# Feed-forward norm of a local-attention stack: the root squared on ScalarE, the product with the variance written back into PSUM, the scaled centred tensor made by one VectorE operation

## The chip, the cores and the metric

One Trainium2 chip runs the same program on its 8 cores, each core on its own sequence of 256 tokens, with no traffic between cores. The metric is the device time of one execution, in microseconds, which is that of the slowest core. The profile is of one execution, and the views below are of its slowest core, core 2.

## The reference, cut to what matters

The model is four levels. Levels 1 and 2 are alike in their second branch: a stack of `DEPTH` layers (2 in level 1, 6 in level 2) of local attention and a gated feed-forward part. The change is in the norm ahead of that feed-forward part:

```python
for each layer:
    h = shift_token(x)                       # half the features come from the token before
    q, k, v = split(h @ wqkv); q, k = l2norm(q)*qs, l2norm(k)*ksc; rotary; local attention
    x = x + o @ wo
    h = shift_token(x)
    mu  = h.mean(-1, keepdims=True)
    var = h.var(-1, keepdims=True)
    h = (h - mu) / jnp.sqrt(var + 1e-05) * lg + lb      # <- the feed-forward norm
    a, g = split(h @ w1 + b1)
    x = x + (a * gelu(g)) @ w2 + b2
```

With `y` a first estimate of `1/sqrt(var+eps)`, the kernel takes one Newton step, `y * (3 - (var+eps)*y*y) / 2`, folded into the scaling of the centred tensor.

## The kernel before, in words

Features lie on the 128 partitions, tokens on the free axis. Levels run one after another: level 0 (`level0`), level 1 and level 2 (both `local_stack`, line 500), level 3 (`level3`). In `local_stack` the work is cut into stages: a stage is one layer for one tile of 128 tokens, so level 1 has 4 stages (heads 8, one unit of eight heads per stage) and level 2 has 12 (heads 16, two units, a and b, per stage). So the feed-forward norm runs 16 times.

The order of the work is written out by hand in two tables, `TWO_UNITS` (line 421, level 2) and `ONE_UNIT` (line 460, level 1). Each tick of a table names, for each engine, tasks and whose they are: `:a` and `:b` are the units of the running stage, `:p` belongs to the stage before, `:pa` and `:pb` to its units. So the feed-forward norm of one stage (`:p`) runs in the middle of the attention of the next. Each engine goes through its list strictly in order; semaphores alone tie the engines together. Between ticks each engine also does pieces of a second branch of the level (a delta rule in level 1, a causal attention in level 2).

The steps of the norm are, in order: `centre` (PE, subtracts the mean, into PSUM), `norm_square` (ACT squares it), `var` (PE, the variance into PSUM, the tensor `narrow_product`), `norm_scale` (ACT: Ln, then Exp with scale -0.5, gives `rstd`), `gain` (DVE: centred times the layer's gain times -0.5, from PSUM to SBUF as `gained`), `norm_rough` (POOL: `gained` times `rstd`, as `rough`), and `norm` (DVE, line 1105): `newton_step` (line 186) makes `rstd*rstd` (line 188) and then `(var+eps)*rstd*rstd` (line 190) in the SBUF tensor `norm_step`; line 1111 makes `(norm_step - 3) * rough`, line 1114 adds the layer's bias and releases `normed`. Behind `normed` stand the six matmuls of `gate` (PE, line 775), then `up`, `gelu`, `hidden`, `down`.

Around the norm in a level-2 stage: POOL does `unit_q:b`, `norm_rough:p`, `unit_k:b` in this order (lines 981, 989, 981). ACT does `norm_scale:p` (lines 946, 948), then a table load for gelu (line 958), then `keep_q:b` (line 903), `keep_k:b` (line 911) and `gelu:p` (line 953). PE does `scores:a` (lines 711, 718), `turn_q:b` (line 678), `gate:p` (line 775), `turn_k:b` (line 678), `up:p` (line 783), `scores:b`. DVE does `refine:b`, `norm:p`, then a reduction of the second branch (line 1813), `less_top:a` (lines 1073, 1078) and `hidden:p` (line 1121).

Of the kernel before, what the change touches and what calls it, by code (L numbers as in the profile page):

```python
# [20 lines left out]
ACT = mybir.ActivationFunctionType  # L21
AX = mybir.AxisListType

P = 128
# [37 lines left out]
class Stage:  # L62
# [20 lines left out]
    def sem(self, name):  # L83
        if name not in self.sems:
            self.sems[name] = self.ctx.enter_context(self.nc.semaphore(f"{self.tag}_{name}"))
        return self.sems[name]
# [99 lines left out]
def newton_step(dve, y, x, eps, product, done, first, guard=ALU.add):  # L186

    dve.tensor_tensor(product, y, y, ALU.mult).then_inc(done, 1)
    dve.wait_ge(done, first + 1)
    dve.scalar_tensor_tensor(product, x, eps, product, guard, ALU.mult).then_inc(done, 1)  # L190
    dve.wait_ge(done, first + 2)
# [218 lines left out]
def paced(first, rate, until, later):  # L410

    def ended(tick):
# [24 lines left out]
     "gpsimd": "unit_k:a add_k:b"},  # L437
    {"tensor": "turn_k:a var:p",
     "scalar": "unit_scale:b keep_k:a norm_scale:p",
     "vector": "norms_q:b gain:p",  # L440
     "gpsimd": ""},
    {"tensor": "",
     "scalar": "",
     "vector": "refine:b norm:p",
     "gpsimd": "unit_q:b norm_rough:p"},
    {"tensor": "",
     "scalar": "gelu_set:p keep_q:b keep_k:b gelu:p",
     "vector": "",
# [20 lines left out]
    {"tensor": "v:a out:p",  # L469
     "scalar": "keep_v:a",  # L470
     "vector": "rotate_k:a refine:a after_attention:p unit_q:a",
     "gpsimd": "unit_k:a norm_rough:p"},
    {"tensor": "centre:p turn_q:a var:p",
     "scalar": "",
     "vector": "",
# [4 lines left out]
     "gpsimd": ""},  # L480
    {"tensor": "scores:a",
     "scalar": "",
     "vector": "gain:p norm:p less_top:a hidden:p",
     "gpsimd": ""},
    {"tensor": "gate:p up:p probs:a",
     "scalar": "norm_scale:p gelu_set:p gelu:p",
# [13 lines left out]
def local_stack(core, level, depth, heads, window, side):  # L500
# [17 lines left out]
    NIC = HIDDEN // P  # L518
# [6 lines left out]

    WIDE, TURN, SCORES, OUT = 0, 2, 3, 5
    SPARE = 4 * (DH + 1)
    OF_STAGE = ("out", "centre", "var", "gate", "up", "down", "after_attention", "norm_square", "norm_scale", "gain",
                "norm_rough", "norm", "gelu_set", "gelu", "exp_set", "hidden", "after_mlp")

    def tasks(s, tick, engine):

        of = {"a": s * U, "b": s * U + 1, "pa": (s - 1) * U, "pb": s * U - 1, "p": s - 1}
        found = [(kind, of[who]) for kind, who in (entry.split(":") for entry in tick[engine].split())]
        return [(kind, i) for kind, i in found if 0 <= i < (S if kind in OF_STAGE else N)]

# [30 lines left out]
    with Stage(core) as st:  # L567
        sem = st.sem
# [8 lines left out]
        wcols = st.sb("cols", [P, 2, 9])  # L577
# [20 lines left out]
        oT = st.sb("oT", [P, 2, 4 * U, P])  # L598
        nsq = st.sb("nsq", [P, P])

        gained = st.sb("gained", [P, P])
        rough = st.sb("rough", [P, P])
        rstd = st.sb("rstd", [P, P])
        norm_step = st.sb("norm_step", [P, P])
        rn_step = st.sb("rn_step", [P, 16])
        floor = st.sb("floor", [P, 2])
        hn = st.sb("hn", [P, P])
# [6 lines left out]
        narrow_product = psum[:, OUT, SPARE:SPARE + P]  # L614
        centred = psum[:, OUT + 1, SPARE:SPARE + P]
# [249 lines left out]
        def scalar(act):  # L865
# [78 lines left out]
            def norm_scale(s):  # L944
                act.wait_ge(sem("var"), s + 1)
                act.activation(rstd[:, :], narrow_product, ACT.Ln, bias=core.c["small"][:, 0:1]).then_inc(sem("norm_ln"), 1)
                act.wait_ge(sem("norm_ln"), s + 1)
                act.activation(rstd[:, :], rstd[:, :], ACT.Exp, scale=-0.5).then_inc(sem("rstd"), 1)

            def gelu(s):  # L950
                act.wait_ge(sem("gate"), s + 1)
                for ic in range(NIC):
                    act.activation(gel[:, ic, :], wide_bank("gate", s)[:, cols(ic, P)], ACT.Gelu,
                                   bias=wcols[:, (s // 2) % 2, NIC + ic:NIC + ic + 1]).then_inc(sem("gelu"), 1)
# [14 lines left out]
        def add(engine, u, kind):  # L969

            engine.wait_ge(sem(("q_rotated", "k_rotated")[kind]), u + 1)
            engine.tensor_tensor(cs[:, kind, u % 3, :], cs[:, kind, u % 3, :], sn[:, kind, u % 2, :],  # L972
                                 ALU.add).then_inc(sem(("q_sum", "k_sum")[kind]), 1)

        def unit(engine, u, kind):

            engine.wait_ge(sem("refined"), REFINED * (u + 1))
            engine.wait_ge(sem(("q_sum", "k_sum")[kind]), u + 1)
            if u >= 2:
                engine.wait_ge(sem("turned"), turn(("turn_q", "turn_k")[kind], u - 2))  # L980
            engine.tensor_tensor(qn[:, kind, u % 2, :].rearrange("p (h d) -> p h d", h=8),  # L981
                                 cs[:, kind, u % 3, :].rearrange("p (h d) -> p h d", h=8),
                                 over(rn[:, u % 2, 8 * kind:8 * kind + 8], [1, 8], [0, DH]),
                                 ALU.mult).then_inc(sem(("q_unit", "k_unit")[kind]), 1)

        def norm_rough(engine, s):
            engine.wait_ge(sem("gained"), s + 1)
            engine.wait_ge(sem("rstd"), s + 1)
            engine.tensor_tensor(rough[:, :], gained[:, :], rstd[:, :], ALU.mult).then_inc(sem("rough"), 1)

        def rotary_work(engine):

            return {"norm_rough": lambda s: norm_rough(engine, s),
                    "add_q": lambda u: add(engine, u, 0), "add_k": lambda u: add(engine, u, 1),
                    "unit_q": lambda u: unit(engine, u, 0), "unit_k": lambda u: unit(engine, u, 1)}

        def gpsimd(pool):
# [7 lines left out]
        def vector(dve):  # L1005
# [44 lines left out]
            def norms(u, kind):  # L1050

                summed = sem(("q_", "k_")[kind] + "summed")
                at = ss[:, u % 2, 8 * kind:8 * kind + 8]
                dve.wait_ge(sem(("q_squared", "k_squared")[kind]), u + 1)
                if u >= 2:
                    dve.wait_ge(sem("refined"), REFINED * (u - 1))
                dve.tensor_reduce(at, sq[:, kind, :].rearrange("p (h d) -> p h d", h=8), AX.X, ALU.add).then_inc(summed, 1)  # L1057
# [38 lines left out]
                    last = dve.tensor_tensor(ym[rows, at], ya[rows, at], narrow_product[rows, :], ALU.add)  # L1096
                last.then_inc(sem("mid"), 1)

            def gain(s):

                dve.wait_ge(sem("norm_squared"), s + 1)
                dve.tensor_scalar(gained[:, :], centred, wcols[:, (s // 2) % 2, 2 * NIC + 1:2 * NIC + 2], -0.5, ALU.mult,
                                  ALU.mult).then_inc(sem("gained"), 1)

            def norm(s):

                dve.wait_ge(sem("rstd"), s + 1)
                newton_step(dve, rstd[:, :], narrow_product, core.c["small"][:, 0:1], norm_step[:, :], sem("norm_step"),
                            2 * s)
                dve.wait_ge(sem("rough"), s + 1)  # L1110
                dve.scalar_tensor_tensor(hn[:, :], norm_step[:, :], -3.0, rough[:, :], ALU.add,
                                         ALU.mult).then_inc(sem("normed"), 1)
                dve.wait_ge(sem("normed"), 2 * s + 1)
                dve.tensor_scalar(hn[:, :], hn[:, :], wcols[:, (s // 2) % 2, 2 * NIC + 2:2 * NIC + 3], None,  # L1114
                                  ALU.add).then_inc(sem("normed"), 1)

            def hidden(s):
# [25 lines left out]
            for layer in range(min(2, depth)):  # L1143
                tables(layer)
            work = {"rotate_q": lambda u: rotate(u, 0), "rotate_k": lambda u: rotate(u, 1),
                    "norms_q": lambda u: norms(u, 0), "norms_k": lambda u: norms(u, 1), "refine": refine,
                    "less_top": less_top, "normal": normal, "after_attention": after_attention, "gain": gain, "norm": norm,
                    "hidden": hidden, "after_mlp": after_mlp}
            return run(dve, "vector", work | rotary_work(dve))

        def total(dve):
# [4 lines left out]
        with st.block() as block:  # L1156
            @block.tensor
            def _(pe):
                interleave(tensor(pe), beside["tensor"](pe), beside["pace"])

            @block.vector
            def _(dve):
                interleave(vector(dve), beside["vector"](dve), beside["pace"])
                if beside["done"]:
                    dve.wait_ge(*beside["done"])
                total(dve)

            @block.gpsimd
            def _(pool):
                interleave(gpsimd(pool), beside["gpsimd"](pool), beside["pace"])  # L1170

            @block.scalar
            def _(act):
                interleave(scalar(act), beside["scalar"](act), beside["pace"])

            block.sync(sync)
# [1516 lines left out]
def program(nc, dram, out):  # L2693
    with ExitStack() as ctx:
        core = Core(nc, ctx, dram)
        core.rel_pitch = 17 * 384
        core.rel_d = nc.dram_tensor("rel_d", (TILES, P * core.rel_pitch), F32, kind="Internal").ap()
        level0(core)
        local_stack(core, "l1", 2, 8, 64, delta_rule)
        core.early.close()  # L2700
        local_stack(core, "l2", 6, 16, 32, causal_attention)
        level3(core, out)
# [17 lines left out]
```

## Time and profile before

| what | value |
|---|---|
| time, median of 3 runs | 612.0 us (610.25 to 615.48) |
| the profiled execution's own time | 615.67 us |
| its span on the slowest core (core 2) | 613.9 us |
| spans of the other cores | 600.5 to 612.7 us |
| busy share of the span, core 2 | PE 80%, DVE 67%, ACT 51%, POOL 31% |

The span is from the first to the last instruction of the core; the 1.8 us beside it lie around the program. In a timeline row the first number is the start in us from the span's start, the second the duration in us, then engine, line, operation, what it writes and reads, shapes, count; in brackets stands how long the engine had been idle before it and what ended that. Rows of one engine may overlap by some hundredths of a microsecond, since the next instruction starts while the last one drains.

### The profile page before, as it was taken

Reading aid. Unit: us, or ns where it says so; the run is one execution under the profiler, and the core shown is the slowest. Engines: PE = TensorE matmul, PEld = TensorE weight load, DVE = VectorE, ACT = ScalarE, POOL = GpSimd, SP = SyncE. Lnnn points to the kernel's source line nnn. Section 1 sums busy time; section 2 is a strip of 40 time slices with the busy share of each in tenths; the row PEclk is TensorE's granted clock in tenths of the full one; section 3 lists DMA queues with packets and bytes.
Section 4 is the critical chain, followed back from the end, with each engine's and each line's share of the span. In section 5 each row is a group of like instructions: output and inputs, shape, how many; then the busy total and the mean of one; then the engine's idle time right before and its main releaser. Section 6 shows DMA issues by size and latency. Waiting matters only on the chain. (4 is left out here: it accounts for less than half of the span.)

```text
span 613.9 us, 14718 instructions; the slowest of 8 cores (600.5 to 613.9 us)
## 1 busy us (share of the span) xinstructions
PE 493.6 (80%) x5794; PEld 342.6 (56%) x5794; DVE 411.7 (67%) x908; ACT 312.7 (51%) x655; POOL 191.2 (31%) x184
## 2 busy tenths in 40 slices
PE   4796467887645799898898999999998765699996
PEld 2695145665421457666566556556556642466874
DVE  2665656776464467887887877876877337946673
ACT  3453223653522366766766767768666334153432
POOL 0440313122001432623614524424425025402330
PEclk9999668998967689999999999999999757799998
DMA  8900420000033600151133133124001007177700
GB/s 235 280 9 7 144 90 19 1 10 18 3 83 117 195 21 19 28 173 51 28 114 110 28 92 132 29 63 160 21 10 36 3 17 188 51 210 218 205 3 9
DMA packets 29267, 49.58 MB, mean 81 GB/s; under 512 B 4752, under 2 KB 22032, under 8 KB 28304
## 3 DMA queue, kind: packets, MB, share of 16 engines
q1 hardware_dynamic: 28928, 48.52, 26.8%
q8 instruction: 46, 0.75, 0.5%
q14 instruction: 21, 0.17, 0.1%
q10 hardware_dynamic: 272, 0.13, 0.1%
HBM read 35.82 MB, written 6.42 MB: 69 GB/s over the span
## 5 line engine op out<-in xcount | busy, mean ns | idle before, releaser
L972 POOL TENSOR_TENSOR s_cs<-s_cs,s_sn 128x512 f32<-128x512 f32 x56 | 70.6, 1270 | 190.6 <-DVE s_sn L1046 190.6
L688 PE MATMUL psum<-s_wqkv,s_ya 128*128 128x512 f32 x168 | 94.2, 662 | 19.7 <-DMA s_wqkv<-in_l_wqkv 16.3
L981 POOL TENSOR_TENSOR s_qn<-s_cs,s_rn 128x512 f32<-128x512 f32 x52 | 54.6, 1051 | 33.5 <-DVE s_rn L1064 33.3
L870 ACT ACTIVATE s_sq<-psum 128x512 f32<-128x512 f32 x56 | 33.4, 597 | 57.6 <-PE psum L688 57.1
L1042 DVE TENSOR_TENSOR s_cs<-psum,s_tab 128x512 f32<-128x512 f32 x56 | 38.5, 687 | 25.3 <-ACT s_sq L870 25.2
L688 PEld LDWEIGHTS psum<-s_wqkv,s_ya 128*128 128x128 f32 x168 | 27.9, 203 | 47.7 <-DVE s_sn L1046 23.5
L678 PE MATMUL psum<-pack_first,s_qn 128*128 128x128 f32 x224 | 38.3, 297 | 10.7 <-DVE s_qn L981 5.7
L958 ACT ACT_TABLE_LOAD x32 | 41.1, 1283 | 0.6
L926 ACT ACTIVATE s_va<-psum 64x256 f32<-64x256 f32 x96 | 36.3, 378 | 8.6 <-PE psum L688 7.4
L1057 DVE TENSOR_REDUCE s_ss<-s_sq 128x8 f32<-128x512 f32 x56 | 36.9, 680 | 4.3 <-ACT s_sq L870 3.9
L1046 DVE TENSOR_TENSOR s_sn<-psum,s_tab 128x512 f32<-128x512 f32 x56 | 38.1, 680 | 0.0
L1915 POOL TENSOR_TENSOR s_expert_weights_low<-s_expert_weights,s_expert_weights_high 128x512 fp32r<-128x512 f32 (+1 forms) x17 | 25.9, 1543 | 36.1 <-ACT s_expert_weights_high L1909 36.1
L678 PEld LDWEIGHTS psum<-pack_first,s_qn 128*128 128x128 f32 x224 | 26.9, 151 | 17.2 <-DVE s_qn L981 7.3
L755 PEld LDWEIGHTS psum<-s_oT,s_wo 128*128 128x128 f32 x224 | 28.8, 201 | 8.7 <-issue 6.7
L2214 PE MATMUL psum<-s_rS,s_qv 128*128 128x384 f32 x64 | 26.8, 518 | 7.5 <-DVE s_raw L2471 5.6
L2422 POOL TENSOR_TENSOR s_sp<-s_sp,s_mx 128x1024 f32<-128x1024 f32 x8 | 15.1, 1893 | 54.5 <-DVE s_mx L2448 54.5
L775 PE MATMUL psum<-s_hn,s_w 128*128 128x128 f32 x96 | 17.1, 321 | 17.0 <-DVE s_hn L1114 17.0
L1947 PE MATMUL psum<-s_expert_x_high,s_expert_weights_low 128*128 128x256 f32 x84 | 30.1, 359 | 0.4 <-DVE s_expert_hid L2044 0.4
L755 PE MATMUL psum<-s_oT,s_wo 128*128 128x128 f32 x224 | 29.3, 285 | 1.4 <-ACT s_oT L937 1.4
L739 PEld LDWEIGHTS psum<-s_vb,s_prT 64*32 64x32 f32 (+1 forms) x832 | 21.0, 111 | 16.3 <-ACT s_prT L896 14.3
L911 ACT ACTIVATE s_kT<-psum 128x512 f32<-128x512 f32 x28 | 16.5, 589 | 26.1 <-PE psum L678 26.1
L718 PE MATMUL psum<-s_kT,s_qT 64*32 64x64 f32 (+1 forms) x1664 | 27.4, 240 | 0.9 <-ACT s_kT L911 0.9
(397 smaller groups left out, 1198.3 us busy)
## 6 DMA issues: line engine op xcount, KB each, us to landing
s_wqkv<-in_l_wqkv SPq DMA_DIRECT2D x6, 1536.0 KB, 11.5
rel_d<-s_raw SPq DMA_DIRECT2D x8, 768.0 KB, 4.5
s_vb<-s_va SPq DMA_DIRECT2D x72, 65.0 KB, 2.1
s_rel<-rel_d SPq DMA_DIRECT2D x8, 512.0 KB, 5.6
s_w<-in_l_w SPq DMA_DIRECT2D x8, 384.0 KB, 11.0
s_wo<-in_l_wo SPq DMA_DIRECT2D x6, 512.0 KB, 11.0
s_expert_weights<-in_l_wg SPq DMA_DIRECT2D x8, 192.0 KB, 5.8
s_expert_weights<-in_l_wu SPq DMA_DIRECT2D x8, 192.0 KB, 5.6
```

The lines of the kernel that those rows point to most:

```text
L678: mm = pe.transpose(psum[:, TURN, cols(j, P)], src(j), ident[:, :])
L688: pe.matmul(wide_bank(kind, u), ya[:, tile(s)], wqkv[:, (s // 2) % 2, cols(i * U + g, BANK)], start=True, stop=True).then_inc(sem(done), 1)
L755: mm = pe.matmul(narrow_product, wo[:, (s // 2) % 2, i, :], oT[:, s % 2, i, :], start=(i == 0), stop=(i == 4 * U - 1), skip_group_check=True)
L870: act.activation(sq[:, kind, :], wide_bank(("q", "k")[kind], u), ACT.Square).then_inc(sem(("q_squared", "k_squared")[kind]), 1)
L926: last = act.activation(va[DH * e:DH * e + DH, r, :].rearrange("p (c j d) -> p c j d", c=2, j=4)[:, c, :, 0:DH], src[DH * c:DH * c + DH, : ...
L958: return lambda s: act.preload_act_table_set(name)
L972: engine.tensor_tensor(cs[:, kind, u % 3, :], cs[:, kind, u % 3, :], sn[:, kind, u % 2, :], ALU.add).then_inc(sem(("q_sum", "k_sum")[kind] ...
L981: engine.tensor_tensor(qn[:, kind, u % 2, :].rearrange("p (h d) -> p h d", h=8), cs[:, kind, u % 3, :].rearrange("p (h d) -> p h d", h=8), ...
L1042: dve.tensor_tensor(cs[:, kind, u % 3, :].rearrange("p (h d) -> p h d", h=8), x, over(tab[:, layer % 2, t, 2 * kind, :], [0, 8], [1, DH]), ...
L1046: dve.tensor_tensor(y.rearrange("p h (f d) -> p h f d", f=2), swapped, over(tab[:, layer % 2, t, 2 * kind + 1, :], [0, 8], [hd, 2], [1, hd ...
L1057: dve.tensor_reduce(at, sq[:, kind, :].rearrange("p (h d) -> p h d", h=8), AX.X, ALU.add).then_inc(summed, 1)
L1947: mm = pe.matmul(at, part[:, j, i, cols(ic, P)], x[:, :], start=(n == 0), stop=(n == len(terms) - 1), skip_group_check=True)
```

## The change

The steps on POOL and DVE ahead of `norm` go. ACT, after `rstd`, also squares it into a new SBUF tensor `inverse`. DVE's `norm` first makes `rough` itself by one operation from the centred tensor in PSUM (gain and `rstd` in one go), then multiplies the variance in place: `narrow_product` in PSUM is read and overwritten with `(var+eps)*inverse`. The next step reads that product from PSUM instead of from SBUF, and the factor -0.5 moves into the last step. Five VectorE operations, two ScalarE activations and one GpSimd operation per norm become four, three and none. Of the table entries below, the first two are of `TWO_UNITS`, the next two of `ONE_UNIT`.

```diff
-     "vector": "norms_q:b gain:p",
+     "vector": "norms_q:b",
...
-     "gpsimd": "unit_q:b norm_rough:p"},
+     "gpsimd": "unit_q:b"},
...
-     "gpsimd": "unit_k:a norm_rough:p"},
+     "gpsimd": "unit_k:a"},
...
-     "vector": "gain:p norm:p less_top:a hidden:p",
+     "vector": "norm:p less_top:a hidden:p",
...
                 act.activation(rstd[:, :], rstd[:, :], ACT.Exp, scale=-0.5).then_inc(sem("rstd"), 1)
+                act.wait_ge(sem("rstd"), s + 1)
+                act.activation(inverse[:, :], rstd[:, :], ACT.Square).then_inc(sem("inverse_var"), 1)
...
-        def norm_rough(engine, s):
-            engine.wait_ge(sem("gained"), s + 1)
-            engine.wait_ge(sem("rstd"), s + 1)
-            engine.tensor_tensor(rough[:, :], gained[:, :], rstd[:, :], ALU.mult).then_inc(sem("rough"), 1)
...
-            def gain(s):
-                dve.wait_ge(sem("norm_squared"), s + 1)
-                dve.tensor_scalar(gained[:, :], centred, wcols[:, (s // 2) % 2, 2 * NIC + 1:2 * NIC + 2], -0.5, ALU.mult,
-                                  ALU.mult).then_inc(sem("gained"), 1)
...
             def norm(s):
                 dve.wait_ge(sem("rstd"), s + 1)
-                newton_step(dve, rstd[:, :], narrow_product, core.c["small"][:, 0:1], norm_step[:, :], sem("norm_step"),
-                            2 * s)
+                dve.scalar_tensor_tensor(rough[:, :], centred, wcols[:, (s // 2) % 2, 2 * NIC + 1:2 * NIC + 2], rstd[:, :],
+                                         ALU.mult, ALU.mult).then_inc(sem("rough"), 1)
+                dve.wait_ge(sem("inverse_var"), s + 1)
+                dve.scalar_tensor_tensor(narrow_product, narrow_product, core.c["small"][:, 0:1], inverse[:, :], ALU.add,
+                                         ALU.mult).then_inc(sem("norm_step"), 1)
+                dve.wait_ge(sem("norm_step"), s + 1)
                 dve.wait_ge(sem("rough"), s + 1)
-                dve.scalar_tensor_tensor(hn[:, :], norm_step[:, :], -3.0, rough[:, :], ALU.add,
+                dve.scalar_tensor_tensor(hn[:, :], narrow_product, -3.0, rough[:, :], ALU.add,
                                          ALU.mult).then_inc(sem("normed"), 1)
                 dve.wait_ge(sem("normed"), 2 * s + 1)
-                dve.tensor_scalar(hn[:, :], hn[:, :], wcols[:, (s // 2) % 2, 2 * NIC + 2:2 * NIC + 3], None,
+                dve.tensor_scalar(hn[:, :], hn[:, :], -0.5, wcols[:, (s // 2) % 2, 2 * NIC + 2:2 * NIC + 3], ALU.mult,
                                   ALU.add).then_inc(sem("normed"), 1)
```

## Rows read from the trace of the kernel before

**Rows 1.** The page, first part: busy us, share of the span, instructions of each engine.

```profile
PE 493.6 (80%) x5794; PEld 342.6 (56%) x5794; DVE 411.7 (67%) x908; ACT 312.7 (51%) x655; POOL 191.2 (31%) x184
```

**Rows 2.** Busy us by stretch: length, five engines, granted clock, DMA share, GB/s.

```profile
232.00:470.00 238.00, 220.98 (x3601) 144.01 (x3601) 188.72 (x403) 165.83 (x359) 95.18 (x91) 1.00 0.23 69
```

**Rows 3.** Waits of PE, 232 to 490 us: total us, times, longest us.

```profile
PE psum L775 <- DVE s_hn L1114: 12.2, 11, 1.3
PE psum L762 <- DVE s_ym L1096: 3.4, 10, 0.6
```

**Rows 4.** Timeline of DVE in one stage of level 2.

```profile
304.40 0.78 DVE L188 TENSOR_TENSOR s_norm_step<-s_rstd 128x128 f32<-128x128 f32 x1 [0.49 <-ACT s_rstd L948]
305.21 0.35 DVE L190 SCALAR_TENSOR_TENSOR s_norm_step<-psum,pack_first,s_norm_step 128x128 f32<-128x128 f32 x1
305.60 1.04 DVE L1111 SCALAR_TENSOR_TENSOR s_hn<-s_norm_step,s_rough 128x128 f32<-128x128 f32 x1
306.67 0.28 DVE L1114 TENSOR_SCALAR s_hn<-s_hn,s_cols 128x128 f32<-128x128 f32 x1
...
308.19 0.69 DVE L1078 TENSOR_TENSOR s_sp<-psum,s_mx 128x512 f32<-128x512 f32 x1
```

**Rows 5.** Timeline of POOL in the same stage.

```profile
303.99 1.04 POOL L981 TENSOR_TENSOR s_qn<-s_cs,s_rn 128x512 f32<-128x512 f32 x1 [1.33 <-DVE s_rn L1064]
304.99 0.50 POOL L989 TENSOR_TENSOR s_rough<-s_gained,s_rstd 128x128 f32<-128x128 f32 x1
305.45 1.04 POOL L981 TENSOR_TENSOR s_qn<-s_cs,s_rn 128x512 f32<-128x512 f32 x1
```

**Rows 6.** Timeline of PE in the same stage.

```profile
305.15 0.66 PE L678 MATMUL psum<-pack_first,s_qn 128*128 128x128 f32 x4
307.01 0.94 PE L775 MATMUL psum<-s_hn,s_w 128*128 128x128 f32 x6 [1.21 <-DVE s_hn L1114]
307.79 0.60 PE L678 MATMUL psum<-pack_first,s_qn 128*128 128x128 f32 x4
```

**Rows 7.** Timeline of ACT in the same stage.

```profile
304.05 0.31 ACT L948 ACTIVATE s_rstd<-s_rstd 128x128 f32<-128x128 f32 x1
304.38 1.28 ACT L958 ACT_TABLE_LOAD   x1
305.84 0.60 ACT L903 ACTIVATE s_qT<-psum 128x512 f32<-128x512 f32 x1 [0.18 <-PE psum L678]
```

**Rows 8.** By tile: all 16 norms; ns min/median/max, first and last start us.

```profile
L188 DVE TENSOR_TENSOR s_norm_step<-s_rstd x16: 292/778/781, 109.6 to 493.2; 128x128 f32<-128x128 f32 x16
L190 DVE SCALAR_TENSOR_TENSOR s_norm_step<-psum,pack_first,s_norm_step x16: 349/351/352, 109.9 to 493.5; 128x128 f32<-128x128 f32 x16
L1111 DVE SCALAR_TENSOR_TENSOR s_hn<-s_norm_step,s_rough x16: 291/1041/1045, 110.3 to 493.9; 128x128 f32<-128x128 f32 x16
```

**Rows 9.** Timeline of DVE, first norm of level 1.

```profile
111.04 0.63 DVE L1114 TENSOR_SCALAR s_hn<-s_hn,s_cols 128x128 f32<-128x128 f32 x1
```

**Rows 10.** Timeline of POOL, first norm of level 1.

```profile
109.67 0.50 POOL L989 TENSOR_TENSOR s_rough<-s_gained,s_rstd 128x128 f32<-128x128 f32 x1 [4.06 <-ACT s_rstd L948]
...
110.82 0.77 POOL L1481 TENSOR_TENSOR s_delta_rkd<-s_delta_rk,s_delta_dec 128x256 f32<-128x256 f32 x1
```

**Rows 11.** ScalarE's Square of the centred tensor from PSUM, by tile, all 16 norms.

```profile
L942 ACT ACTIVATE s_nsq<-psum x16: 277/277/278, 105.6 to 491.6; 128x128 f32<-128x128 f32 x16
```

**Rows 12.** Timeline of PE, the level-2 stage with the shortest wait.

```profile
425.24 0.94 PE L775 MATMUL psum<-s_hn,s_w 128*128 128x128 f32 x6 [0.48 <-DVE s_hn L1114]
```

**Rows 13.** Timeline of DVE, last norm of level 2 (no attention beside it).

```profile
493.21 0.29 DVE L188 TENSOR_TENSOR s_norm_step<-s_rstd 128x128 f32<-128x128 f32 x1 [0.93 <-ACT s_rstd L948]
...
494.26 0.29 DVE L1114 TENSOR_SCALAR s_hn<-s_hn,s_cols 128x128 f32<-128x128 f32 x1
```

**Rows 14.** Timeline of PE, first norm of level 1.

```profile
111.73 0.49 PE L775 MATMUL psum<-s_hn,s_w 128*128 128x128 f32 x2 [0.70 <-DVE s_hn L1114]
```

**Rows 15.** Timeline of DVE, third norm of level 1.

```profile
154.80 0.29 DVE L1111 SCALAR_TENSOR_TENSOR s_hn<-s_norm_step,s_rough 128x128 f32<-128x128 f32 x1 [0.31 <-POOL s_rough L989]
```

More of the change, by code:

```diff
@@ L527, in local_stack @@
     SPARE = 4 * (DH + 1)
-    OF_STAGE = ("out", "centre", "var", "gate", "up", "down", "after_attention", "norm_square", "norm_scale", "gain",
-                "norm_rough", "norm", "gelu_set", "gelu", "exp_set", "hidden", "after_mlp")
+    OF_STAGE = ("out", "centre", "var", "gate", "up", "down", "after_attention", "norm_square", "norm_scale",
+                "norm", "gelu_set", "gelu", "exp_set", "hidden", "after_mlp")
     def tasks(s, tick, engine):
@@ L599, in local_stack @@
         nsq = st.sb("nsq", [P, P])
-        gained = st.sb("gained", [P, P])
         rough = st.sb("rough", [P, P])
         rstd = st.sb("rstd", [P, P])
-        norm_step = st.sb("norm_step", [P, P])
+        inverse = st.sb("inverse", [P, P])
         rn_step = st.sb("rn_step", [P, 16])
@@ L984, in unit @@
                                  ALU.mult).then_inc(sem(("q_unit", "k_unit")[kind]), 1)
-        def norm_rough(engine, s):
-            engine.wait_ge(sem("gained"), s + 1)
-            engine.wait_ge(sem("rstd"), s + 1)
-            engine.tensor_tensor(rough[:, :], gained[:, :], rstd[:, :], ALU.mult).then_inc(sem("rough"), 1)
         def rotary_work(engine):
-            return {"norm_rough": lambda s: norm_rough(engine, s),
-                    "add_q": lambda u: add(engine, u, 0), "add_k": lambda u: add(engine, u, 1),
+            return {"add_q": lambda u: add(engine, u, 0), "add_k": lambda u: add(engine, u, 1),
                     "unit_q": lambda u: unit(engine, u, 0), "unit_k": lambda u: unit(engine, u, 1)}
@@ L1146, in vector @@
                     "norms_q": lambda u: norms(u, 0), "norms_k": lambda u: norms(u, 1), "refine": refine,
-                    "less_top": less_top, "normal": normal, "after_attention": after_attention, "gain": gain, "norm": norm,
+                    "less_top": less_top, "normal": normal, "after_attention": after_attention, "norm": norm,
                     "hidden": hidden, "after_mlp": after_mlp}
```

## The prediction

> **What bounds the kernel now.** I read the page first, then the busy time by stretch, then the waits of PE, then one stage on each engine. PE has the largest busy share [rows 1]. In level 2, from 232 to 470 us, it is busy 221.0 of 238 us at the full granted clock [rows 2], so there the time is PE's work plus PE's waits, and a step on another engine counts only where PE waits for it. The list of PE's waits has one such place far ahead of all others: `gate` (L775) waits for the norm's last VectorE step (L1114) 11 times, 12.2 us in total, against 3.4 us for the next entry [rows 3]. That is about 1.1 us in each of the 11 stages that have attention beside the norm.
>
> The reader should now see what that wait is made of. In the stage at 304 us PE ends its transposes at 305.81 and starts `gate` at 307.01 [rows 6], right behind L1114, which runs from 306.67 to 306.96 [rows 4]. The chain on DVE starts at 304.40, when ACT's Exp is done at 304.36 [rows 7], and takes 2.56 us for four small steps: 0.78, 0.35, 1.04 and 0.28 us [rows 4]. The two long ones are not long by their size: the same forms take 0.29 us where no attention runs beside them [rows 8, 13]. Laid beside POOL's rows the cause shows. L188 ends at 305.18, 0.15 us after POOL's `unit_q:b` ends (303.99 + 1.04 = 305.03); L1111 ends at 306.64, 0.15 us after `unit_k:b` ends (305.45 + 1.04 = 306.49) [rows 4, 5]. Both take two SBUF tensors and are held while a POOL operation runs. L190, which takes one operand from PSUM, lies beside POOL's `norm_rough` and takes 0.35 us there, as in all 16 norms (349 to 352 ns) [rows 4, 5, 8]: one PSUM operand and one in SBUF is not held.
>
> **The change, part by part.** All steps are placed on that stage, from 304.40.
>
> The new first step (`rough`, PSUM and SBUF) replaces L188. Its form is L190's, so 0.35 us [rows 8] and not held: 304.40 to 304.75, against 305.18 before.
>
> ACT's Square starts when Exp ends. Nothing in the trace squares from SBUF to SBUF; the nearest rows are Square from PSUM, 0.28 us [rows 11], and Exp from SBUF, 0.31 us [rows 7]. I take 0.31, the one with the same source; either way it ends by 304.70, beside `rough`, and costs the chain nothing. Without that cover it would cost 0.31. It pushes the gelu table load back: 304.70 + 1.28 = about 306.00, so `keep_q:b` starts at 306.0 and not 305.84 and ends near 306.6 [rows 7]. PE needs that copy only for `turn_k:b`, behind `gate` (0.94 us, 0.78 to the next start) [rows 6]; with `gate` starting after 306.1, `turn_k:b` comes at 306.9. Cost nothing; 0.3 us of slack.
>
> The product in place: the form is L190's but for its output, and no VectorE instruction of this trace writes PSUM. Bounds: from below the 0.29 of a step from SBUF to SBUF [rows 13], from above the 0.69 of L1078, which reads PSUM over four times the width [rows 4]. I take 0.35 [rows 8], the row that differs in the output alone: 304.78 to 305.13.
>
> The scaling by `rough` reads its product from PSUM: again 0.35 and not held, 305.17 to 305.52, against 306.64.
>
> The last step (L1114's successor) stays SBUF to SBUF with one tensor. Here I don't carry 0.28 us over. With `norm_rough` gone from POOL's queue, `unit_k:b` starts at 304.99, where `norm_rough` did, and ends about 306.03 [rows 5]. The step would start at 305.55, inside it. Is a step with one SBUF tensor held too? One row tells: in the first norm of level 1 L1114 took 0.63 us, from 111.04 to 111.67, and POOL's L1481 ran until 111.59 [rows 9, 10]. So it is held, and ends 0.08 us after POOL. I place its end at 306.03 + 0.08 = 306.11, against 306.96: the chain is 0.85 us shorter. This wait also covers the unknown of the product: at its upper price the step would start at 305.89 and end at 306.17, 0.06 us later.
>
> `gain` before ran while DVE waited for ACT anyway (idle 0.49 us ahead of L188 [rows 4]); its removal gains nothing. The removed POOL step lets `unit_k:b` end 0.46 us earlier, for a transpose that PE reaches only behind `gate`; nothing.
>
> Sum for level 2: ten stages at 0.85 us; in the eleventh PE waits only 0.48 us [rows 12], of which I take 0.43. That is 8.9 us. What PE does behind `gate` is back to back, and the DVE and ACT steps there start from `gate` or from the norm's end, so the whole rest of the stage moves with it. In the twelfth norm no unit runs on POOL: the old chain is 1.34 us [rows 13], the new one 0.35 + 0.35 + 0.35 + 0.29 with three gaps of 0.03 to 0.04 = 1.44. It loses 0.10.
>
> Level 1: the first norm had PE waiting 0.70 us [rows 14] and DVE held by two POOL products of the second branch that stood behind `norm_rough`, on a queue idle for 4.06 us [rows 10]. Those products have no wait of their own, so they run before the norm now, and the new chain, 1.44 us from 109.56, ends at 111.00 and not at 111.67: 0.66 gained. In the place that they move to, DVE does `unit_q`, of two SBUF tensors; one product in its way would cost at most 0.7 us, once. In the third norm a wait of 0.31 us for POOL's `rough` goes [rows 15], which leaves about 0.13 gained; the second and the fourth lose 0.10 each. Level 1 together: 0.6 gained.
>
> In all 8.9 - 0.1 + 0.6 = 9.4 us. The profiled execution took 615.67 us, its span is 613.9; taken off it, 606.3. It was 3.7 us above the median of 612.0, and the terms don't depend on what made it so; off the median I get 602.6.
>
> With the product at its upper bound the ten stages give 0.79 each and the five norms without a hold lose 0.34 more each: 9.4 - 0.6 - 1.7 = 7.1 us, 604.9.
>
> **The rivals.** First, the last step is not held, by a luckier order or because `unit_k:b` ends sooner: the chain is 1.12 us shorter, PE's waits shrink to about nothing (11.2 of the 12.2 us), and the sum is 11.8 us: 600.2. For it: PE's wait list allows it [rows 3]. Against it: the 0.63 us row [rows 9].
>
> Second, the gain is given back at the next wait. PE stops again for `less_top`, `ym` or a copy, as DVE at 189 us busy of 238 is itself full [rows 2]. Then the time lies between 602.6 and 612. For it: DVE runs without a break from the norm's end to L1078 [rows 4], and PE's second `scores` need that. Against it: those steps start at the norm's end and move with it, and the waits of PE elsewhere are short [rows 3].
>
> Third, the change doesn't do what it says: the hold belongs to a working POOL, not to operands in SBUF. Then `rough` takes 0.78, the product is held by `unit_k:b` to 306.18, and the last step ends at 306.88; a stage gains 0.08 and the time is about 611. A price list points the same way. The Trainium skill ("VectorE: DVE Perf Modes", section on the TRN2 errata) gives an operation from PSUM 62 cycles more of fixed cost than one from SBUF, 0.065 us each at its clock; by that alone, an estimate, two more PSUM readers in 16 norms would make the kernel about 2 us slower, 614. The trace has the same difference (0.35 against 0.29 [rows 8, 13]), but against the whole rival stands L190, never stretched in 16 norms [rows 8].
>
> Fourth, slower: VectorE's write into PSUM. If the in-place product is not 0.35 us but much longer, all 16 norms pay on PE's path. The hold covers it up to about 0.6 us; the gain is used up at about 1.1 us (0.75 us more in 16 norms is 12), three times the nearest row; at 1.5 us the time would be 612 + 6 = 618. No row shows such a write, so I can't exclude it, but L190, which has all of its form but the output, never took more than 0.352 us [rows 8].
>
> **How the numbers follow.** Forecast 0.58, last step not held 0.14, given back 0.18, hold without regard to operands 0.05, slow write 0.05. The likeliest time is 602.6. Its own bounds are 600.2 and 604.9; half of the given-back case takes the range to 609, and some scatter of the runs below takes it to 599.5. A measurement of this kernel can tell about 1% from no change, so faster means below 605.9: the forecast (but for a little of its edge), the first rival and some of the second, 0.75. Slower, above 618.1: 0.04. The rest, 0.21, is within 1%.
>
> **What would show it.** In the changed profile, in each of the 11 stages: three VectorE steps of about 0.35 us, not stretched; the last step stretched to about 0.55 us and ending just after POOL's `unit_k:b`; that unit's start directly behind `unit_q:b`; Square of about 0.31 us ahead of the table load; PE's wait ahead of L775 near 0.3 us and not 1.1, in all about 3 us; and stages about 0.85 us shorter than now. PE's other waits must stay as they are. I am wrong if the product's row is above 0.6 us, if the first or third step is stretched beside POOL, or if the waits for `ym` and `less_top` grow by what L775's lose.

## The result and the profile after

The changed kernel took 605.36 us (median of 4 runs, 604.06 to 606.11) against 612.73 us of the kernel before in the same runs (610.25 to 615.48): ratio 0.9857, interval 0.982 to 0.9895. In a later round (e7 below) it was 606.32 against 615.86, ratio 0.9839 (0.9797 to 0.988). Medians here and below are of all runs, while ratios and intervals leave out the slow ones, in which the cores of one die had a lower granted clock. The forecast was 9.4 us off the median; 7.4 us came off here and 9.5 in the later round, so the total time alone can't show how far the forecast was off.

The views below are of the profiled execution, 605.98 us, on its slowest core, core 4 (span 604.2 us). First DVE, in the stage that answers to [rows 4]; columns as there.

```profile
303.61 0.35 DVE L1097 SCALAR_TENSOR_TENSOR s_rough<-psum,s_cols,s_rstd 128x128 f32<-128x128 f32 x1 [0.49 <-ACT s_rstd L947]
303.95 0.36 DVE L1100 SCALAR_TENSOR_TENSOR psum<-psum,pack_first,s_inverse 128x128 f32<-128x128 f32 x1
304.35 0.29 DVE L1104 SCALAR_TENSOR_TENSOR s_hn<-psum,s_rough 128x128 f32<-128x128 f32 x1
304.67 0.65 DVE L1107 TENSOR_SCALAR s_hn<-s_hn,s_cols 128x128 f32<-128x128 f32 x1
```

No step with a PSUM operand is stretched, though POOL works all the time. Its row, for [rows 5], is now `unit_q` and `unit_k` back to back:

```profile
303.20 2.04 POOL L982 TENSOR_TENSOR s_qn<-s_cs,s_rn 128x512 f32<-128x512 f32 x2 [1.33 <-DVE s_rn L1059]
```

POOL ends at 305.24, the last step of the norm at 305.32: held, and released 0.08 us behind POOL, as forecast. The chain takes 1.71 us where it took 2.56. Over all 16 norms (by tile; ns min/median/max) the answers to [rows 8] are:

```profile
L1100 DVE SCALAR_TENSOR_TENSOR psum<-psum,pack_first,s_inverse x16: 357/359/360, 112.4 to 483.9; 128x128 f32<-128x128 f32 x16
L1104 DVE SCALAR_TENSOR_TENSOR s_hn<-psum,s_rough x16: 291/291/292, 112.8 to 484.3; 128x128 f32<-128x128 f32 x16
L1107 DVE TENSOR_SCALAR s_hn<-s_hn,s_cols x16: 286/651/655, 113.1 to 484.6; 128x128 f32<-128x128 f32 x16
```

PE in the same stage, for [rows 6], and its waits from 232 to 480 us, for [rows 3]:

```profile
304.36 0.66 PE L677 MATMUL psum<-pack_first,s_qn 128*128 128x128 f32 x4
305.38 0.94 PE L774 MATMUL psum<-s_hn,s_w 128*128 128x128 f32 x6 [0.36 <-DVE s_hn L1107]
306.15 0.60 PE L677 MATMUL psum<-pack_first,s_qn 128*128 128x128 f32 x4
```
```profile
PE psum L761 <- DVE s_ym L1091: 3.4, 10, 0.6
PE psum L774 <- DVE s_hn L1107: 3.2, 10, 0.4
```

`gate` waits 0.36 us here where it waited 1.21; in all 3.2 us and not 12.2. The total time has a scatter that the norm has no part in (from the first projection of level 1 to the start of the last `down` of that level, the eight cores of one execution take 107.6 to 109.3 us before and 107.1 to 110.8 after). So below I also give the ten stage periods of level 2: from the start of Exp in its first norm to that in its eleventh, median of the eight cores. Before it is 237.67 us, after it 231.44: 6.2 us, of which the prediction had 8.1 (nine stages at 0.85 and one at 0.43). 1.9 us are missing. They were not lost at the norm: counted from the start of Exp, `gate` comes 8.3 us earlier in the ten stages together. What follows it lost them. This is ACT in the stage at 349 us:

```profile
348.97 0.31 ACT L947 ACTIVATE s_rstd<-s_rstd 128x128 f32<-128x128 f32 x1
349.31 0.31 ACT L949 ACTIVATE s_inverse<-s_rstd 128x128 f32<-128x128 f32 x1
349.53 0.58 ACT L1766 ACTIVATE s_exp_scores<-psum 128x512 f32<-128x512 f32 x1
350.13 1.28 ACT L959 ACT_TABLE_LOAD   x1
351.42 0.60 ACT L902 ACTIVATE s_qT<-psum 128x512 f32<-128x512 f32 x1
```

and PE beside it:

```profile
351.08 0.94 PE L774 MATMUL psum<-s_hn,s_w 128*128 128x128 f32 x6 [0.21 <-DVE s_hn L1107]
352.16 0.63 PE L677 MATMUL psum<-pack_first,s_qn 128*128 128x128 f32 x4
```

An exponential of the second branch (L1766) stands here between Square and the table load, so `keep_q` (L902) ends only at 352.02, and `turn_k` (L677), which needs the bank that it empties, starts 1.08 us behind `gate` and not 0.77 as in the stage at 305 us. In the trace of before that distance is 0.77 in all ten stages; in the trace of after it is 0.77 in four and 1.03 to 1.17 in the six where ACT has work of the second branch at this point. The sum of the excess is 1.9 us. One of the six is of another kind, the stage at 418 us. First ACT, then PE:

```profile
419.08 0.59 ACT L1770 ACTIVATE s_head_mx<-psum 64x512 f32<-64x512 f32 x1 [0.19 <-PE psum L1722]
```
```profile
421.72 0.63 PE L677 MATMUL psum<-pack_first,s_qn 128*128 128x128 f32 x4 [0.33 <-ACT s_qT L902]
```

ACT waits for PE here behind Square, and `keep_q` ends 3.34 us behind the start of Exp, exactly as before the change; but `gate` now comes 2.31 us behind it and not 2.97, and `turn_k` can't follow. Its excess of 0.40 us is not Square's.

### The profile page after: what moved, and what is told of

It is laid out like the page before. It is cut to its first block and busy times, and to the rows that moved or that the text cites. A ratio compares the mean times of both kernels' runs of the same rounds, so it can differ in the third digit from the quotient of the medians.

```text
span 604.2 us, 14686 instructions; the slowest of 8 cores (597.9 to 604.2 us)
## 1 busy us (share of the span) xinstructions
PE 489.8 (81%) x5794; PEld 338.6 (56%) x5794; DVE 397.6 (66%) x892; ACT 317.6 (53%) x671; POOL 184.2 (30%) x168
## 5 line engine op out<-in xcount | busy, mean ns | idle before, releaser
L677 PE MATMUL psum<-pack_first,s_qn 128*128 128x128 f32 x224 | 38.0, 296 | 12.3 <-DVE s_qn L982 6.1
L677 PEld LDWEIGHTS psum<-pack_first,s_qn 128*128 128x128 f32 x224 | 26.2, 149 | 19.5 <-DVE s_qn L982 7.5
L754 PEld LDWEIGHTS psum<-s_oT,s_wo 128*128 128x128 f32 x224 | 27.4, 192 | 8.5 <-issue 6.7
L754 PE MATMUL psum<-s_oT,s_wo 128*128 128x128 f32 x224 | 27.8, 276 | 1.4 <-ACT s_oT L936 1.4
L677 PE MATMUL psum<-pack_first,s_sp 128*128 128x128 f32 x128 | 21.9, 296 | 7.7 <-DVE s_sp L1073 5.9
L717 PE MATMUL psum<-s_kT,s_qT 64*32 64x64 f32 (+1 forms) x1664 | 27.2, 240 | 0.8 <-ACT s_kT L910 0.8
L717 PEld LDWEIGHTS psum<-s_kT,s_qT 64*32 64x32 f32 (+1 forms) x1664 | 22.1, 114 | 9.2 <-ACT s_kT L910 6.3
```

The lines of the kernel that those rows point to most:

```text
L677: mm = pe.transpose(psum[:, TURN, cols(j, P)], src(j), ident[:, :])
L717: mm = pe.matmul(psum[W * w:W * w + W, SCORES + e, cols(j, KW)], qT[rows, u % 2, j, cols(w, W)], kT[rows, key_slot(u), j, t * P + W * w:t ...
L754: mm = pe.matmul(narrow_product, wo[:, (s // 2) % 2, i, :], oT[:, s % 2, i, :], start=(i == 0), stop=(i == 4 * U - 1), skip_group_check=True)
```

## Experiments

Theory: VectorE's steps with SBUF operands were held by the working POOL; the change gains by taking the tensors from PSUM and by a shorter POOL queue, and loses a part on ScalarE's queue, where Square pushes `keep_q` back. Rivals stand with each run. The first four ran in one round (before: 616.26 us), the others in a later one (before: 615.86 us); the first two rows of the table are of the round of the result.

| kernel | time, us | ratio to before (interval) | ten stage periods, us |
|---|---|---|---|
| before | 612.73 | | 237.67 |
| after | 605.36 | 0.9857 (0.982 to 0.9895) | 231.44 |
| e1_rough_only | 609.85 | 0.99 (0.9866 to 0.9933) | 234.05 |
| e2_product_sbuf | 609.08 | 0.9878 (0.9831 to 0.9924) | 233.31 |
| e3_no_square | 604.41 | 0.9801 (0.9751 to 0.9851) | 229.91 |
| e4_last_from_psum | 605.46 | 0.9815 (0.9757 to 0.9872) | 230.61 |
| e5_keep_q_first | 602.82 | 0.9785 (0.9752 to 0.9819) | 230.58 |
| e6_no_square_no_hold | 604.14 | 0.9816 (0.9767 to 0.9866) | 229.43 |
| e7_change_again | 606.32 | 0.9839 (0.9797 to 0.988) | 231.81 |

The stage periods of one kernel agree within 0.1 us on half or more of the cores; on the others they are longer, by 0.7 to 1.8 us at most, in every kernel, the change itself included. Differences of the total below about 3 us between the kernels are not told apart by the intervals; the stage periods tell smaller ones. But their medians, too, differ by 0.4 us between two executions of the change itself (231.44 and, in e7, 231.81), since the number of longer cores differs; the cores that agree show 231.4 both times.

**e1, one part alone.** The changed kernel without Square, with the Newton product of before:

```diff
-                act.wait_ge(sem("rstd"), s + 1)
-                act.activation(inverse[:, :], rstd[:, :], ACT.Square).then_inc(sem("inverse_var"), 1)
...
-                dve.scalar_tensor_tensor(narrow_product, narrow_product, core.c["small"][:, 0:1], inverse[:, :], ALU.add,
-                                         ALU.mult).then_inc(sem("norm_step"), 1)
+                newton_step(dve, rstd[:, :], narrow_product, core.c["small"][:, 0:1], norm_step[:, :], sem("norm_step"),
+                            2 * s)
```

> One part alone: the scaled centred tensor by one VectorE operation from PSUM (no step on POOL, no separate gain), but the Newton product as before on VectorE, in SBUF, with no Square on ScalarE. Hold theory (a VectorE step with two SBUF tensors waits for the running POOL operation): in level 2 the square of the root is held until unit_q ends and the scaling until unit_k ends, 0.15 us behind each; the chain from Exp to the end of the norm is 2.10 us (2.56 before, 1.71 after the change), the ten stage periods from the first to the eleventh Exp of level 2 about 233.1 us (237.7 before, 231.4 after the change), the time about 607.5 us. Rival (the gain is that of the removed POOL step and of fewer VectorE operations, where the operands lie doesn't matter): as the whole change, 231.4 us and 605.4 us.

DVE, then POOL, in the stage at 304 us of this kernel:

```profile
303.98 0.51 DVE L188 TENSOR_TENSOR s_norm_step<-s_rstd 128x128 f32<-128x128 f32 x1
304.53 0.35 DVE L190 SCALAR_TENSOR_TENSOR s_norm_step<-psum,pack_first,s_norm_step 128x128 f32<-128x128 f32 x1
304.92 0.63 DVE L1100 SCALAR_TENSOR_TENSOR s_hn<-s_norm_step,s_rough 128x128 f32<-128x128 f32 x1
```
```profile
303.31 2.09 POOL L980 TENSOR_TENSOR s_qn<-s_cs,s_rn 128x512 f32<-128x512 f32 x2 [1.33 <-DVE s_rn L1057]
```

POOL's pair ends at 305.40; the scaling (L1100) ends at 305.55, 0.15 behind it, and the square (L188) is held behind the first of the pair. The periods are 234.05 us (233.7 on the cores that agree) against 233.1 by the theory and 231.4 by the rival. So 3.6 to 3.9 us of the 6.2 come without Square and without a product in PSUM. Both long steps are still held here; but with `norm_rough` gone `unit_k` ends 1.72 us behind Exp's end and not 2.13, and the scaling that it holds ends 0.41 us earlier with it. The rest, 2.3 to 2.6 us, needs the product in PSUM and the square made elsewhere. (The totals of e1 and e2 are 2.3 and 1.6 us above those expected; in their round the kernel before took 3.5 us more, too.)

**e2, the product in SBUF.** One operand of the changed kernel:

```diff
-                dve.scalar_tensor_tensor(narrow_product, narrow_product, core.c["small"][:, 0:1], inverse[:, :], ALU.add,
+                dve.scalar_tensor_tensor(norm_step[:, :], narrow_product, core.c["small"][:, 0:1], inverse[:, :], ALU.add,
...
-                dve.scalar_tensor_tensor(hn[:, :], narrow_product, -3.0, rough[:, :], ALU.add,
+                dve.scalar_tensor_tensor(hn[:, :], norm_step[:, :], -3.0, rough[:, :], ALU.add,
```

> The changed kernel with one edit: the product with the variance goes to a tensor in SBUF and not in place into PSUM, so the scaling step has two SBUF tensors. Hold theory: that step is held until 0.15 us behind the end of unit_k, the last step then takes 0.29 us and is free; the chain is 2.10 us and not 1.71. In the stages where PE waits for keep_q behind gate most of that is covered; the ten stage periods are about 233.5 us (231.4 in the changed kernel), the time about 607.5 us. Rival (the place of the product doesn't matter, PSUM operands only cost): the scaling takes 0.29 us, chain 1.71 us or less, 231.4 us and 605.4 us.

DVE and POOL in the stage at 303 us of this kernel:

```profile
303.61 0.35 DVE L1101 SCALAR_TENSOR_TENSOR s_norm_step<-psum,pack_first,s_inverse 128x128 f32<-128x128 f32 x1
303.99 1.05 DVE L1105 SCALAR_TENSOR_TENSOR s_hn<-s_norm_step,s_rough 128x128 f32<-128x128 f32 x1
305.08 0.28 DVE L1108 TENSOR_SCALAR s_hn<-s_hn,s_cols 128x128 f32<-128x128 f32 x1
```
```profile
302.85 2.04 POOL L983 TENSOR_TENSOR s_qn<-s_cs,s_rn 128x512 f32<-128x512 f32 x2 [1.34 <-DVE s_rn L1060]
```

The same arithmetic with both tensors in SBUF takes 1.05 us, ending 0.15 us behind POOL (304.89), where it took 0.29 from PSUM. That SBUF alone doesn't cost this is seen in the same kernel: in the five norms that have no POOL operation beside them the step takes 0.29 us. The periods are 233.31 (forecast 233.5). This is the cleanest evidence for the hold: one tensor's place and nothing else.

**e3, no Square.** In level 2 ScalarE leaves out the Square, and VectorE multiplies by the root twice:

```diff
+                if U == 2:
+                    return
                 act.wait_ge(sem("rstd"), s + 1)
...
+                if U == 2:
+                    dve.scalar_tensor_tensor(narrow_product, narrow_product, core.c["small"][:, 0:1], rstd[:, :], ALU.add,
+                                             ALU.mult).then_inc(sem("norm_step"), 1)
+                    dve.wait_ge(sem("norm_step"), 2 * s + 1)
+                    dve.tensor_tensor(narrow_product, narrow_product, rstd[:, :], ALU.mult).then_inc(sem("norm_step"), 1)
+                    dve.wait_ge(sem("norm_step"), 2 * s + 2)
```

> The changed kernel, but in level 2 ScalarE doesn't square the root: VectorE multiplies the variance in PSUM by the root twice (one operation more). ScalarE-queue theory (Square pushes the table load and keep_q back, and in six of eleven stages of level 2, those where ScalarE also has an exponential of the second branch, turn_k then waits for keep_q): the extra VectorE step disappears under the hold of the last step, so the chain stays 1.71 us; the space from gate to turn_k falls from 1.08 to 0.77 us in those stages; ten stage periods about 229.7 us (231.4 in the changed kernel), the time about 604 us (the last norm of level 2 is 0.3 us longer). Rival (that wait is due to the exponential and the table load alone, or the extra step delays the norm): 231.4 us or more, 605.4 us or more.

DVE in the stage at 302 us, where the last step is held for less time and ends where it did; then PE in the stage at 349 us, one of those with an exponential on ACT:

```profile
302.48 0.30 DVE L1105 TENSOR_TENSOR psum<-psum,s_rstd 128x128 f32<-128x128 f32 x1
302.82 0.29 DVE L1113 SCALAR_TENSOR_TENSOR s_hn<-psum,s_rough 128x128 f32<-128x128 f32 x1
303.14 0.41 DVE L1116 TENSOR_SCALAR s_hn<-s_hn,s_cols 128x128 f32<-128x128 f32 x1
```
```profile
349.32 0.94 PE L774 MATMUL psum<-s_hn,s_w 128*128 128x128 f32 x6 [0.21 <-DVE s_hn L1116]
350.10 0.63 PE L677 MATMUL psum<-pack_first,s_qn 128*128 128x128 f32 x4
```

The distance from `gate` to `turn_k` is back to 0.78, the chain is as long as with Square (1.72 us), and the periods fall to 229.91: 1.5 us of the missing 1.9, as forecast (229.7). So the loss was Square's, on ScalarE's queue. In the one stage where ACT waits for PE just there (L1770 in the trace of after) `turn_k` is still late, 1.17 us behind `gate` with Square and 1.16 without.

**e4, nothing held.** The scaling writes PSUM in place, and the last step reads it:

```diff
-                dve.scalar_tensor_tensor(hn[:, :], narrow_product, -3.0, rough[:, :], ALU.add,
+                dve.scalar_tensor_tensor(narrow_product, narrow_product, -3.0, rough[:, :], ALU.add,
...
-                dve.tensor_scalar(hn[:, :], hn[:, :], -0.5, wcols[:, (s // 2) % 2, 2 * NIC + 2:2 * NIC + 3], ALU.mult,
+                dve.tensor_scalar(hn[:, :], narrow_product, -0.5, wcols[:, (s // 2) % 2, 2 * NIC + 2:2 * NIC + 3], ALU.mult,
```

> The changed kernel with the scaling written in place into PSUM, so that the last step of the norm reads PSUM and has no SBUF tensor. Hold theory: the last step isn't held by unit_k and takes 0.35 us and not 0.65; the chain is 1.42 to 1.48 us and not 1.71; in the stages without a wait for keep_q PE gains 0.2 to 0.3 us each, in the six others nothing, as turn_k then waits longer for keep_q; ten stage periods about 230.4 us (231.4 in the changed kernel), the time about 604.8 us. Rival (any last step beside unit_k is stretched, or the chain is no longer what PE waits for): the last step still takes about 0.65 us, 231.4 us and 605.4 us.

DVE in the stage at 301 us, and PE in that at 348 us:

```profile
302.28 0.35 DVE L1107 TENSOR_SCALAR s_hn<-psum,s_cols 128x128 f32<-128x128 f32 x1
```
```profile
347.97 0.94 PE L774 MATMUL psum<-s_hn,s_w 128*128 128x128 f32 x6
349.35 0.63 PE L677 MATMUL psum<-pack_first,s_qn 128*128 128x128 f32 x4 [0.44 <-ACT s_qT L902]
```

The last step takes 0.35 us and not 0.65; PE no longer waits for the norm there at all, and waits 0.44 us for `keep_q` instead. The periods are 230.61 (forecast 230.4): 0.8 us gained, from the stages without that second wait.

**e5, e4 with `keep_q` first.** One entry of `TWO_UNITS` besides e4's edit:

```diff
-     "scalar": "gelu_set:p keep_q:b keep_k:b gelu:p",
+     "scalar": "keep_q:b gelu_set:p keep_k:b gelu:p",
```

> e4 (last step of the norm reads PSUM, nothing held) and in level 2 ScalarE does keep_q ahead of the table load for gelu and not behind it. ScalarE-queue theory: turn_k no longer waits for keep_q, PE's wait ahead of gate is nearly gone, all ten stages gain about 0.3 us on the changed kernel: ten stage periods 228.5 us (231.4 in the changed kernel, 230.6 in e4), the time about 603 us. Rival (the wait only moves: with the table load between keep_q and keep_k, gelu comes 0.1 to 0.4 us later and PE waits ahead of down instead): 230.5 us or more, 605 us or more.

PE's waits from 240 to 470 us:

```profile
PE psum L761 <- DVE s_ym L1091: 3.4, 10, 0.6
PE psum L717 <- ACT s_kT L910: 2.7, 11, 0.3
PE psum L677 <- DVE s_sp L1073: 1.8, 4, 0.8
```

The rival was right that the wait only moves: the wait for the norm and that for `keep_q` are gone, and a new one of 2.7 us stands at the second `scores` (L717), for `keep_k`, which now comes behind the table load. It had named another place, `down`. The periods are 230.58 (228.5 by the theory, 230.5 or more by the rival), no better than e4. The total is the theory's 603 all the same, and not by its reason: the median of 602.82 us (601.72 to 603.24) is the lowest of the study, 3.5 us below the change in the same round (605.13 to 606.72, and one run of 611.97); the stage periods account for 0.9 to 1.2 of that, and what the rest is stays open.

**e6, e3 and e4 together, epsilon as an immediate.**

```diff
-                    dve.scalar_tensor_tensor(narrow_product, narrow_product, core.c["small"][:, 0:1], rstd[:, :], ALU.add,
+                    dve.scalar_tensor_tensor(narrow_product, narrow_product, 1e-5, rstd[:, :], ALU.add,
```

> e3 and e4 together (no Square in level 2, the last step reads PSUM), with epsilon as an immediate and not as a column in SBUF. The last step takes 0.35 us and isn't held; the chain in level 2 is 1.63 us (1.75 in e3), the ten stage periods about 229 us (229.9 in e3), the time about 603.5 us. On the price of the operands: if a step of 0.35 us is dearer than one of 0.29 because it reads PSUM, the product stays at 0.36 us; if it is the column that it takes as a scalar, it falls to 0.30 us with the immediate.

DVE in the stage at 303 us:

```profile
302.70 0.35 DVE L1099 SCALAR_TENSOR_TENSOR s_rough<-psum,s_cols,s_rstd 128x128 f32<-128x128 f32 x1 [0.49 <-ACT s_rstd L947]
302.97 0.29 DVE L1102 SCALAR_TENSOR_TENSOR psum<-psum,s_rstd 128x128 f32<-128x128 f32 x1
303.29 0.30 DVE L1105 TENSOR_TENSOR psum<-psum,s_rstd 128x128 f32<-128x128 f32 x1
```

The chain ends 1.64 us behind Exp's end and the periods are 229.43, the shortest here, 2.0 us below the change (forecast 229). The product falls from 0.36 to 0.29 us although it still reads and writes PSUM. The norms of level 1 show the same with nothing else changed in the step: 358 ns in e3 with the column, 300 ns in e6 with the immediate, four of four.

**e7, the change again**, for comparison in the round of e5 and e6.

> The changed kernel itself, for comparison on the same chip: ten stage periods 231.4 us, the time 1.2 to 1.6% below the kernel before.

The periods are 231.81 us (231.4 on the cores that agree) and the ratio is 0.9839; the interval holds the ratio of the result.

## Why the prediction was right, and where not

The bound: right. PE's wait for L1114 was the gain; it fell from 12.2 to 3.2 us.

The hold: right, and shown by e2. VectorE steps with two SBUF tensors wait for the running POOL operation, those with one tensor in PSUM and one in SBUF don't. The Trainium skill ("SBUF — State Buffer", section "SBUF: two separate sides") has the rule: VectorE and GpSimd share a pair of ports, a lock that one of them holds for a whole instruction, and VectorE needs it with two SBUF inputs or in a mode that uses both ports. The rows agree: 1.05 us in e2 against 0.29.

The last step, held although it has one SBUF tensor: right to the hundredth (1.71 us for the chain, end 0.08 us behind POOL). It was read from a single row of level 1 [rows 9]; e4 shows the same step unheld at 0.35 us.

The POOL step that went: the prediction counted its earlier `unit_k` at nothing, for PE's transpose, and that holds for the transpose. But the end of a held chain follows POOL's. The sum has this in the place of the last step's end, without saying how much of the 0.85 us it is; e1 shows 0.41 us per stage, with both holds still there.

Square on ScalarE: wrong. The prediction has "Cost nothing; 0.3 us of slack". The slack was read in one stage, where ACT has nothing else at this point, and taken for all. In five of the ten stage periods ACT also has work of the second branch behind Exp; Square's 0.31 us comes out there as 0.26 to 0.31 us of PE's time each, 1.5 us in all, and e3, which leaves Square out, gets 1.5 back.

What moves with the norm: wrong in one stage. The prediction lets every DVE and ACT step behind `gate` start from `gate` or from the norm's end. `keep_q` starts from neither but from ACT's own queue, and in the stage at 418 us it ends as late as before, with Square or without; 0.40 us of what `gate` won there went back. Together with Square this is the second rival, the gain given back at another wait, in part; the prediction had looked for it on DVE.

The product in place: 0.36 us, taken at 0.35. The slow write into PSUM, the rival on the other side, doesn't exist here: 357 to 360 ns in 16 norms.

The scaling from PSUM: 0.29 us, and not 0.35. I had put the difference between 0.35 and 0.29 down to the read from PSUM. e6 shows that in the product it is the column taken as a scalar: with an immediate the product takes 0.29 us, to and from PSUM. The Trainium skill ("VectorE: DVE Perf Modes", section on the TRN2 errata) charges an operation from PSUM 62 cycles more than one from SBUF; for steps with two tensors of 128 columns of fp32 these runs don't show it (the scaling takes 291 ns from SBUF where it isn't held, and 291 from PSUM), and the measurement decides. The last step, with one tensor, is another matter: with the same column it takes 286 ns from SBUF where it isn't held, and 351 ns from PSUM in e4. Why the two kinds of step differ is not shown here. The cost of this error was nil in level 2, where the hold covers it.

Level 1: the first norm's chain went from 2.14 to 1.38 us (0.66 shorter expected, 0.76 measured), the third's from 1.64 to 1.38, and the other two are 0.02 longer (0.10 expected). POOL's two products moved ahead, beside `unit_q` on DVE, which takes 1.14 us as before. The prediction allowed for a product that holds DVE there; it is POOL that waits, for its first product now takes 1.18 us and not 0.72. What all this is worth in time isn't shown: the length of the level scatters by 1.7 to 3.7 us among the cores.

The sum: 9.4 us forecast, 7.4 measured. The time of 605.36 us lies 0.5 us above the upper bound that the prediction gave its own forecast, and that bound was for a slow write, which didn't occur. The stage periods fell short by 1.9 us, of which Square and the stage at 418 us explain most. That this is nearly the difference of the totals is partly chance, as the later round, with 9.5 us off and the same stage periods, shows.

## What to carry to other kernels

When a VectorE step is longer than its size explains, lay its end beside GpSimd's: an end 0.08 to 0.15 us behind a GpSimd operation's was a hold in this kernel, and it went where an operand came from PSUM. Where the operand has to stay in SBUF, a shorter GpSimd queue still ends the hold earlier, as in e1. Slack read in one stage holds for stages with the same neighbours only: look at the busiest variant of a repeated stage on every engine that gets an operation more. And a step added beside a wait that is about to shrink must be costed against what is left of that wait.

## What the runs showed of the hardware beyond that

In these runs a waiting VectorE step got its turn between two GpSimd operations that follow back to back. In e1 the held square ends at 304.49, 0.14 us behind the first of POOL's pair (303.31 + 1.04 = 304.35), while the second, which starts at 304.31, takes 1.09 us and not 1.04. It is so in all 11 stages with attention. The hold went the other way, too: a GpSimd product of level 1 takes 1.18 us beside a VectorE step of two SBUF tensors that started before it, and 0.72 us where it went first.

A column as a scalar operand cost a VectorE step of two tensors and 128 columns, one of them in PSUM, about 0.06 us (358 ns with it, 300 without); a write into PSUM and not into SBUF cost 8 ns (the product 359 against 351 ns in e2, the scaling 299 in e4 against 291).
